# Stages between and after the attention layers, moved into the last 48 steps of the edge stages

### What does this kernel compute?

```python
def _gat_conv(x, W, att_src, att_dst, b, src, dst):
    n = x.shape[0]
    h = (x @ W).reshape(n, HEADS, HID)
    a_s = jnp.einsum('nhc,hc->nh', h, att_src)
    a_d = jnp.einsum('nhc,hc->nh', h, att_dst)
    e = jax.nn.leaky_relu(a_s[src] + a_d[dst], NEG_SLOPE)
    m = jax.ops.segment_max(e, dst, num_segments=n)
    ex = jnp.exp(e - m[dst])
    denom = jax.ops.segment_sum(ex, dst, num_segments=n)
    alpha = ex / denom[dst]
    msg = h[src] * alpha[:, :, None]
    out = jax.ops.segment_sum(msg, dst, num_segments=n)
    return out.reshape(n, HEADS * HID) + b
...
h = _gat_conv(x, W1, att_src1, att_dst1, b1, src, dst)
h = jax.nn.elu(h)
h = _gat_conv(h, W2, att_src2, att_dst2, b2, src, dst)
h = jax.nn.elu(h)
return h
...
x = x + _L1_gnn_ref(h, ...)
return x
```

### What does the change do?

`gat_between` and `gat_out` are gone as stages. Their work on block k is issued in `gat_edges` itself, by a pipeline whose step d runs behind edge step 416 + d, with 12 to 15 further steps after the last edge step: own edge in step k + 6, division in k + 7, negative part and exponential in k + 8, ELU in k + 9; then in the first layer transposition in k + 10, its copy to SBUF in k + 11, the product in k + 12, its evacuation in k + 13 and the store in k + 14, and in the second layer the residual in k + 10 and the store in k + 11.

The operations differ in part. The own edge is added by four operations of VectorE for each block, one a head, before the division (before: one on GpSimd and one on VectorE). The division is on VectorE in both layers (before: four operations of ScalarE in `gat_out`). The bias comes in through a third product on TensorE, and ScalarE evacuates the result with three copies (before: two on ScalarE and an addition on VectorE). Buffers are fewer: the product has one PSUM bank (before four), the transposed block one copy in SBUF (before eight). In the last 48 steps the sums of the edges turn through three PSUM banks, not four. The second layer's weights are loaded and prepared at the start of the first edge stage.

```diff
@@ -209,10 +209,8 @@
         phase(nc, s, prepare, a)
         phase(nc, s, conv_edges, a)
         phase(nc, s, conv_to_gat, a)
-        phase(nc, s, gat_edges, s.h_rows[0])
-        phase(nc, s, gat_between, a)
-        phase(nc, s, gat_edges, s.h_rows[1])
-        phase(nc, s, gat_out, a, out)
+        phase(nc, s, gat_edges, s.h_rows[0], NextRows, a)
+        phase(nc, s, gat_edges, s.h_rows[1], Output, out)
 
...
@@ -1229,13 +1230,21 @@
     heads = lambda t: t.rearrange("p (h s) -> p h s", h=HEADS)
     at0 = lambda t: heads(t)[:, :, 0]
     ps = s.ps
-    bank = [0, 1, 6, 7]
+    banks = lambda pair: (0, 1, 6, 7)[pair % 4] if pair < PAIRS else (0, 1, 6)[pair % 3]
+    user_of = [None] * STEPS
+    latest = {}
+    for pair in range(STEPS):
+        user_of[pair] = latest.get(banks(pair))
+        latest[banks(pair)] = pair
     WIDE = 8 * PARTS
     looked = [ps[:, b, 0:HALF * WIDE] for b in (2, 4)]
-    scT, scale_ps, max_ps, row_ps = ps[:, 3, 0:P], ps[:, 3, P:P + HEADS], ps[:, 5, 0:P], ps[0:1, 5, P:2 * P]
+    max_ps, row_ps, scT, scale_ps = ps[:, 5, 0:P], ps[0:1, 5, P:2 * P], ps[:, 5, 2 * P:3 * P], ps[:, 5, 3 * P:3 * P + HEADS]
     ADDS = STEPS_IN + 1
+    z_after = lambda pair: pair // STEPS_IN * ADDS + pair % STEPS_IN + 2
     CHAINED = 13
     last_group = SCORED_GROUPS - 1
+    final = final_of(nc, s, given, h_rows, z_ok, z_after, part, room)
+    assert o[0] <= BLOCKS * FEAT
 
     with nc.Block() as block:
...
                             falls(g + 1, 1 - u)
...
             group(last_group - 1, (last_group - 1) % 2, more=False)
-            group(last_group, last_group % 2, final=True)
+            group(last_group, last_group % 2, ends_here=True)
...
+            for d in range(STEPS - PAIRS, final.LAST):
+                final.scalar(act, d)
 
         @block.tensor
...
@@ -1377,30 +1392,33 @@
                 pair = g * STEPS_IN + q
                 pe.wait_ge(msg_ok, pair + 1)
                 pe.wait_ge(sel_ok, pair + 1)
-                if not (isinstance(g, int) and g == 0 and q < 4):
-                    pe.wait_ge(z_ok, g * ADDS + 1 + q - 3 if q >= 4 else (g - 1) * ADDS + 1 + q - 3 + STEPS_IN)
+                if user_of[pair] is not None:
+                    pe.wait_ge(z_ok, z_after(user_of[pair]))
                 for k in range(2):
-                    last = t.matmul(ps[:, bank[q % 4], 0:ROW], sel[:, q % SELS, k, :], ring[:, u * SCORED + 2 * q + k, :], start=(k == 0), stop=(k == 1))
+                    last = t.matmul(ps[:, banks(pair), 0:ROW], sel[:, q % SELS, k, :], ring[:, u * SCORED + 2 * q + k, :], start=(k == 0), stop=(k == 1))
                 last.then_inc(agg_ok, 1)
 
-            def group(g, u, final=False):
...
                         for piece in {9: (scans, carry, maxima), 12: (edges,), 14: (fallen,)}.get(q, ()):
                             piece(g + 1, 1 - u)
+                    final.vector(dve, g * STEPS_IN + q - PAIRS)
+            final.vector_first(dve)
             step(v.tensor_copy(parts[:, :, 0, :], s.asd[:, :, :]))
             step(v.tensor_copy(wide, parts[:, :, 0, :]))
...
             dve.wait_ge(zero_ok, 1)
+            final.vector_start(dve)
             for i in range(2):
...
@@ -1544,267 +1565,267 @@
             run_all(last_group, 2, group)
             group(last_group, last_group % 2, True)
             add(last_group, STEPS_IN - 1)
-
-
-def own_shares(nc, s, exp_ok, sums_ok, room):
...
+class Final:
+
+    BATCH, OWNS = 4, 3
+
+    def __init__(self, nc, s, h_rows, z_ok, z_after, aux, old):
+        self.nc, self.s, self.h_rows, self.z_ok, self.z_after, self.aux, self.old = nc, s, h_rows, z_ok, z_after, aux, old
+        self.q = {n: s.sem(n) for n in "own_exp total_ok rec_ok join_ok x_ok neg_ok exp_ok in_ok".split()}
+        self.loaded = [s.sem("own_rows") for _ in range(self.OWNS)]
+        self.hself = aux(self.OWNS * ROW).rearrange("p (u f) -> p u f", u=self.OWNS)
+        self.own, self.rec = (aux(3 * self.BATCH * HEADS).rearrange("p (b k h) -> p b k h", b=3, h=HEADS) for _ in range(2))
+        self.ne = old[:, 0:2 * FEAT].rearrange("p (u f) -> p u f", u=2)
+        self.sums = s.sums.rearrange("p (k f) -> p k f", f=ROW)
...
+    def load_own(self, sp, k):
+        if k >= self.OWNS:
+            sp.wait_ge(self.q["join_ok"], k - self.OWNS + 1)
+        sp.dma_start(self.hself[:, k % self.OWNS, :], self.h_rows[k * P:(k + 1) * P, :]).then_inc(self.loaded[k % self.OWNS], 16)
+
+    def weigh_own(self, act, d):
+        if self.batch(d):
+            m, first, last = self.batch(d)
+            act.wait_ge(self.z_ok, self.z_after(last + PAIRS - 1))
+            if m >= 3:
+                act.wait_ge(self.q["join_ok"], (m - 2) * self.BATCH)
+            self.nc.scalar.activation(self.own[:, m % 3, 0:last - first + 1, :], self.sums[:, first:last + 1, SUMS:ROW], ACT.Exp,
+                                      scale=-1.0).then_inc(self.q["own_exp"], 1)
+
+    def invert(self, dve, d):
+        if self.batch(d):
+            m, first, last = self.batch(d)
+            v, n = self.nc.vector, last - first + 1
+            total = self.sums[:, first:last + 1, 0:SUMS].rearrange("p k (h f) -> p k h f", h=HEADS)[:, :, :, HID]
+            rec = self.rec[:, m % 3, 0:n, :]
+            dve.wait_ge(self.q["own_exp"], m + 1)
+            v.tensor_tensor(rec, total, self.own[:, m % 3, 0:n, :], ALU.add).then_inc(self.q["total_ok"], 1)
+            dve.wait_ge(self.q["total_ok"], m + 1)
+            v.reciprocal(rec, rec).then_inc(self.q["rec_ok"], 1)
+
+    def join(self, dve, k):
+        x, mine = self.heads_of(k), self.by_head(self.hself[:, k % self.OWNS, 0:SUMS])
+        m, at = k // self.BATCH % 3, k % self.BATCH
+        dve.wait_ge(self.loaded[k % self.OWNS], (k // self.OWNS + 1) * 16)
+        for h in range(HEADS):
+            last = self.nc.vector.scalar_tensor_tensor(x[:, h, 0:HID], mine[:, h, 0:HID], self.own[:, m, at, h:h + 1], x[:, h, 0:HID], ALU.mult, ALU.add)
+        last.then_inc(self.q["join_ok"], 1)
+
+    def divide(self, dve, k):
+        x = self.heads_of(k)[:, :, 0:HID]
+        dve.wait_ge(self.q["join_ok"], k + 1)
+        dve.wait_ge(self.q["rec_ok"], k // self.BATCH + 1)
+        rec = self.rec[:, k // self.BATCH % 3, k % self.BATCH, :].unsqueeze(2).broadcast_to([P, HEADS, HID])
+        self.nc.vector.tensor_tensor(x, x, rec, ALU.mult).then_inc(self.q["x_ok"], 1)
+
+    def negative(self, act, k):
+        act.wait_ge(self.q["x_ok"], k + 1)
+        if k >= 2:
+            act.wait_ge(self.q["in_ok"], k - 1)
+        self.nc.scalar.activation(self.by_head(self.ne[:, k % 2, :]), self.heads_of(k)[:, :, 0:HID], ACT.Relu, scale=-1.0).then_inc(self.q["neg_ok"], 1)
+
+    def exp(self, act, k):
+        act.wait_ge(self.q["neg_ok"], k + 1)
+        self.nc.scalar.activation(self.ne[:, k % 2, :], self.ne[:, k % 2, :], ACT.Exp, scale=-1.0).then_inc(self.q["exp_ok"], 1)
+
+    def elu(self, dve, k, to):
+        dve.wait_ge(self.q["exp_ok"], k + 1)
+        self.nc.vector.scalar_tensor_tensor(self.by_head(to), self.by_head(self.ne[:, k % 2, :]), -1.0, self.heads_of(k)[:, :, 0:HID],
+                                            ALU.add, ALU.max).then_inc(self.q["in_ok"], 1)
+
+
+class NextRows(Final):
+
+    LAST = BLOCKS + 14
+
+    def __init__(self, nc, s, a, *rest):
+        super().__init__(nc, s, *rest)
+        self.a = a
+        self.p = {n: s.sem(n) for n in "bias_ok hrow_one tr_ok tr_sb mm_ok mm_used wt att_z prep_t prep_sb prep_mm prep_ok".split()}
+        self.stored = [s.sem("h_stored") for _ in range(3)]
+        self.hrow = self.aux(3 * ROW).rearrange("p (u f) -> p u f", u=3)
+        self.hc = [s.w8[:, 544:544 + FEAT], self.aux(FEAT)]
+        self.hT = self.old[:, 2 * FEAT:3 * FEAT].rearrange("p (h n) -> p h n", h=2)
+        self.w = attention_weights(nc, s, a, "2", self.p, self.old[:, 0:512], s.w8[:, 0:544])
+        self.turned, self.rows = s.ps[:, 7, 0:FEAT], s.ps[:, 3, 0:264]
+
+    def sync_start(self, sp):
+        self.w.load(sp)
+        sp.dma_start(self.s.bias[:, :], self.a["b2"].rearrange("(o n) -> o n", o=1).broadcast_to([P, FEAT])).then_inc(self.p["bias_ok"], 16)
+
+    def sync(self, sp):
+        for k in range(self.OWNS):
+            self.load_own(sp, k)
+        for d in range(self.LAST):
+            if self.OWNS <= d - 4 < BLOCKS:
+                self.load_own(sp, d - 4)
+            k = d - 14
+            if 0 <= k < BLOCKS:
+                sp.wait_ge(self.p["mm_used"], k + 1)
+                sp.dma_start(self.s.h_rows[1][k * P:(k + 1) * P, :], self.hrow[:, k % 3, :]).then_inc(self.stored[k % 3], 16)
+        for u in range(3):
+            sp.wait_ge(self.stored[u], 16 * ((BLOCKS + 2 - u) // 3))
+
+    def tensor_start(self, pe):
+        self.w.multiply(pe)
+        pe.wait_ge(self.p["bias_ok"], 16)
+
+    def tensor(self, pe, d):
+        t, k = self.nc.tensor, d - 12
+        if 0 <= k < BLOCKS:
+            pe.wait_ge(self.p["tr_sb"], k + 1)
+            if k:
```

(247 more changed lines are left out.)

84 lines of the change are left out of this document (removed).

### What does the profiler show before the change?

How to read it: one execution, slowest core, us unless ns; L and a number is a source line. 1 busy time by engine, 2 the same in 40 slices (tenths; PEclk the granted TensorE clock), 3 DMA queues, 4 the chain that set the end, 5 groups by cost and what they waited for, 6 DMA issues and landing times. The chain is left out here.

```text
span 4397.3 us, 56934 instructions
## 1 busy us (share of the span) xinstructions
PE 2878.7 (65%) x11125; PEld 1784.8 (41%) x11125; DVE 3018.4 (69%) x8069; ACT 2570.1 (58%) x7845; POOL 2858.8 (65%) x2918
## 2 busy tenths in 40 slices
PE   4699999999999782555645545555355465555541
PEld 3344444444444472433433433333243343333331
DVE  7799999999999654655655656566465565555657
ACT  3599999999999542444434434434244344444448
POOL 2266666666666306777777777723777777777763
PEclk8799999999999996777777777778677777777875
DMA  5333333333333244445545455424444544545535
GB/s 165 103 98 98 98 98 97 98 97 98 97 98 98 80 132 140 142 130 143 142 131 142 135 138 142 130 63 128 131 142 130 143 138 134 143 131 142 141 102 177
DMA packets 274569, 540.55 MB, mean 123 GB/s; under 512 B 73156, under 2 KB 161983, under 8 KB 274240
## 3 DMA queue, kind: packets, MB, share of 16 engines
q0 software_dynamic: 134912, 376.36, 31.1%
q1 hardware_dynamic: 132308, 154.29, 11.2%
q10 hardware_dynamic: 7020, 6.40, 0.4%
HBM read 495.47 MB, written 41.31 MB: 122 GB/s over the span
## 5 line engine op out<-in xcount | busy, mean ns | idle before, releaser
L1248 POOL DMA_INDIRECT arena<-h_rows,idx x1856 | 1857.8, 1001 | 758.6 <-issue 526.2
L1383 PE MATMUL ps<-arena,z 128*128 128x264 f32 x3712 | 1191.0, 471 | 145.7 <-DVE arena L1495 145.6
L766 POOL DMA_INDIRECT arena<-y_rows,idx x928 | 902.6, 973 | 534.7 <-ACT arena L797 238.6
L1503 DVE TENSOR_TENSOR z<-ps,z 128x264 f32 x928 | 391.1, 421 | 911.0 <-PE ps L1383 905.7
L1383 PEld LDWEIGHTS ps<-arena,z 128*128 128x128 f32 x3712 | 785.4, 230 | 320.0 <-DVE arena L1495 195.9
L795 ACT ACTIVATE arena<-arena 128x128 f32<-128x128 f32 x2784 | 904.7, 389 | 8.8 <-DVE arena L887 1.6
L840 PE MATMUL ps<-arena 128*128 128x512 f32 x1856 | 872.7, 593 | 0.0
L1299 ACT ACTIVATE z<-iota,dst_x 128x128 f32<-128x128 f32 x1856 | 641.7, 393 | 26.2
L1495 DVE TENSOR_TENSOR arena<-arena,z 128x520 f32<-128x520 f32 x928 | 635.0, 685 | 0.0
L1362 PE MATMUL ps<-ident,z 128*128 128x128 f32 x58 | 27.5, 475 | 907.3 <-ACT z L1280 907.3
L1307 ACT ACTIVATE z<-z 128x256 f32<-128x256 f32 x928 | 380.3, 410 | 328.1 <-PE ps L1383 327.2
(11 more groups left out here) (231 smaller groups left out, 3210.0 us busy)
## 6 DMA issues: line engine op xcount, KB each, us to landing
z<-lo_rows SPq DMA_DIRECT2D x116, 512.0 KB
arena<-h_rows,idx POOLq DMA_INDIRECT x1856
arena<-y_rows,idx POOLq DMA_INDIRECT x928, 2.8
z<-seg_rows SPq DMA_DIRECT2D x232, 64.0 KB
h_rows<-arena SPq DMA_DIRECT2D x98, 132.0 KB, 1.8
arena<-h_rows SPq DMA_DIRECT2D x98, 132.0 KB, 2.8
arena<-res_rows SPq DMA_DIRECT2D x98, 128.0 KB, 2.8
arena<-in_ea_rows SPq DMA_DIRECT2D x464, 8.0 KB
```

The source lines that it names most:

```text
L766: pool.indirect_dma_start(out=ring[:, r, :], out_offset=None, in_=s.y_rows, in_offset=bass.IndirectOffsetOnAxis(ap=rows_of[:, u, n:n + 1], ...
L1248: pool.indirect_dma_start(out=ring[:, u * SCORED + n, :], out_offset=None, in_=h_rows, in_offset=bass.IndirectOffsetOnAxis(ap=s.idx[:, u, ...
L1383: last = t.matmul(ps[:, bank[q % 4], 0:ROW], sel[:, q % SELS, k, :], ring[:, u * SCORED + 2 * q + k, :], start=(k == 0), stop=(k == 1))
L1503: v.tensor_tensor(dst, ps[:, bank[q % 4], 0:ROW], dst, ALU.add).then_inc(z_ok, 1)
```

### What were the times without the change?

| | |
|---|---|
| time, median of 3 runs | 4402.29 us (4401.98 to 4402.72) |
| the profiled execution's own time | 4399.08 us |
| its span | 4397.3 us |
| VectorE busy | 3018.4 us (69%) |
| TensorE busy | 2878.7 us (65%) |
| GpSimd busy | 2858.8 us (65%) |
| ScalarE busy | 2570.1 us (58%) |
| mean granted TensorE clock | 0.828 |

### What did the forecast say?

VectorE was to bound the second layer's end (gain about 19 us), a single-buffer chain of ScalarE and TensorE the first's (loss about 20 us). These nearly cancel; with small stalls the forecast was 4405 us, range 4370 to 4445.

### What happened to the run time?

Change in run time: -0.35%.

The changed kernel takes 4385.76 us (median of 9 runs, 4382.88 to 4387.76) where the kernel before takes 4401.98 us in the same comparison (9 runs, 4398.15 to 4402.95). The ratio is 0.9965, with a 95% interval of 0.9955 to 0.9975: about 15 us faster. The profiled execution took 4388.52 us and has a span of 4386.5 us.

What follows compares the result with a forecast made beforehand.

Steps and rivals of the forecast that it cites:

- The mechanism of the second layer: Second layer's end: VectorE bounds it at 147 us against 166 before, a gain of about 19 us.
- VectorE's work: Second layer's end: output work adds 1.75 us a block, 86 us for 49, to VectorE's 51.5 us busy.
- the length of the first layer's chain: First layer's end: about 217 us with scores against 205 us before; with the final barrier, about 20 us lost.
- the closed loop: First layer's end: one PSUM bank and one transposed copy chain ScalarE evacuation, TensorE product and ScalarE copy; 4.6 us a step.
- The step with edge work: First layer's end, from d = 12: each step takes 4.6 us with hand-overs.
- ScalarE's part: First layer's end, each step: copies, negative and exponential about 1.8 us, plus 0.9 us for the edges.
- TensorE's six instructions: First layer's product: six matrix instructions at 0.29 us each, 1.7 us a step.
- The steps with edge work on ScalarE: First layer's end: 36 steps from d = 12, at 4.6 us each.
- The last 13 steps: End of the first layer, after the 36 steps from d = 12: 3.5 us each.
- The score work: First layer's end: scores included in the total of about 217 us, given 6 us of it.
- The allowance for stalls: Whole kernel: small stalls between in-order engines are likelier added than missed, so 4405 us, within 0.2% of before.
- The two parts: Second layer's gain of about 19 us and first layer's loss of about 20 us, said to nearly cancel.

### Why was the prediction wrong?

The prediction was 4405 us, a little slower than before, in a range of 4370 to 4445 us. The measured 4385.76 us lies in the range, but on the other side of the kernel before: the ratio is 0.9965 (0.9955 to 0.9975).

**The main cause of the outcome.** The change moves 234 us of stages (143 between the layers, 91 after them) into steps of the edge stages that had gaps of an engine only here and there, so nearly all of it comes back as longer steps: by the spans 9.8 us are gained in the second layer and 3.2 us in the first. With the second layer alone changed the kernel kept about 10 of its about 15 us. In the second layer the 91 us stage came back as 81 us of longer steps, because VectorE is full in them (138.7 us busy of 147). That it is VectorE was shown by a run that adds a node's own edge in one operation in place of four, with one head's weight for all: the second layer fell by 16.3 us. In the first layer the 143 us stage came back as 140 us, because a closed loop over a single PSUM bank sets the step, 4.22 us with no engine full: with two banks for the product the step fell to 3.25 us and the layer by 37.1 us.

**The mechanism of the second layer was right, its gain too large.** The prediction let VectorE pace the second layer's end. It had 147 us from the last but one wait for gathers to the end, in place of 166: 19 us gained. It was 155.5 us. VectorE's work was sized well: its busy time in the stretch rose by 87.3 us (51.5 to 138.7), where 86 had been added. A block costs about 1.9 us and not 1.75 (the four operations of 64 elements take 0.78 us together, the three of 256 elements 0.34 each, and sums and reciprocals, 0.43 us for four blocks, had been left out), but some of the first blocks' operations lie ahead of the stretch. What the sum lacked is VectorE's idle time, 8.3 us of the 147. Of it 4.5 us are one wait for ScalarE, which was itself held until the last group's gathers had landed: they were issued until 4281.6 us, in the kernel before until 4268.0. And 8.5 us pass from VectorE's last operation to the end, where 10 were kept for that and for the pipeline.

**The step that failed: the length of the first layer's chain.** The prediction named the closed loop (evacuation on ScalarE, product on TensorE, copy on ScalarE), and that was right: with the bias's product left out the step fell by 0.43 us, both with edge work and without, and with two PSUM banks for the product by 0.97 us, to 3.25 us. But it priced the loop at 4.6 us a step with edge work, 3.5 without, and at 217 us in all, which with the final barrier made a loss of 20 us; measured were 4.22, 3.34 and 193 us, and a gain of 3.2 us. The 24 us are made up as follows.

- The step with edge work: 0.38 us too long, 12 us in 31 steps. ScalarE's part was added up from whole durations, 2.7 us, where instructions back to back on one engine overlap, and takes 2.43: two selections of 0.39 us each take 0.68 us together, and the operation behind the 0.38 us copy starts 0.28 us after it. TensorE's six instructions were put at 1.7 us and take 1.55. The hand-overs are 0.25 us, not 0.2.
- The steps with edge work on ScalarE were counted as 36 and are 31, as ScalarE makes its selections four steps ahead: 6 us.
- The last 13 steps were put at 3.5 us; nine take 3.34 and the last four, with no negative part and exponential left, 2.5: 5 us.
- The score work had been given 6 us. It stretched five steps by 3.9 us in all, and one early product, at the lower granted clock (0.50), took 1.4 us more: 1 us.

Against the 24 us, the first product started at 2854.8 us and not at 2850; 2.2 us of that is the later start of the whole layer in this execution.

**The allowance for stalls.** The two parts nearly cancelled in the sum, and then "small stalls" were added. In the first layer's end there are few: with edge work and no score work nearly all steps are within 0.02 us of 4.22, and the error there came from summing durations and pointed the other way, 23 us. In the second layer's end stalls did come, the 8.3 us above, and the error was 9 us toward slower. That the time stayed within the range is partly luck: two errors of opposite sign.

### What carries over to other kernels?

Work moved into steps that already run is paid by whichever engine or loop is full there, so its gain is the old stage less what the steps grow by, to be worked out for each of the places: here 91 us of stage gave 10 and 143 gave 3. A pipeline over several engines with a single buffer between two of them can run at the sum around that loop and not at its busiest engine, as it did here: a second PSUM bank took 37 us out of the first layer, more than twice what the change itself had gained. When such a loop is priced from a trace, take the time from start to start of successive instructions, not their durations, and count for each engine which steps it still works in.

### What was not expected of the hardware?

With less work for TensorE the granted clock fell. With the bias's product left out, TensorE had run in steps of 3.79 and then 2.91 us; from 2992.3 us on the clock was at 0.50, and the same step took 3.88 us (columns: stretch, its length, busy us and instructions of PE, PEld, DVE, ACT and POOL, granted clock, DMA share, GB/s):

```profile
2985.00:2992.30 7.30, 5.01 (x21) 3.09 (x20) 4.29 (x16) 3.21 (x13) 0.00 (x0) 1.00 0.38 113
2992.30:2996.00 3.70, 2.76 (x6) 1.47 (x6) 1.80 (x8) 1.36 (x8) 0.00 (x0) 0.50 0.21 63
```

The changed kernel, whose TensorE has eight matrix instructions for each block in this place where this one has six, was granted 1.00 in it and took 3.34 us:

```profile
3000.00:3036.00 36.00, 22.88 (x96) 15.15 (x96) 15.64 (x60) 16.29 (x67) 0.00 (x0) 1.00 0.21 67
```

So a shorter loop came out slower in its last steps than the longer one. TensorE's busy share does not tell the two apart: 5.01 of 7.30 us (69%) just before the clock fell, 22.88 of 36 us (64%) where it stayed up. Why it fell is open.

The gathers themselves got longer where VectorE is full:

```profile
L1257 POOL DMA_INDIRECT arena<-h_rows,idx x90 | 106.0, 1178 | 27.4 <-issue 25.6 <-PE ps L1398 1.8
```

That mean is over the second layer's last 240 us. In the last stretch alone, after the last but one wait, 29 gathers took 43.6 us (1.50 us each), where the same 29 took 29.2 us (1.01 each) in the kernel before. That is why the last group came 13.6 us later and VectorE then waited 4.5 us. Single ones take up to 2.8 us:

```profile
4269.00 2.44 POOL L1257 DMA_INDIRECT arena<-h_rows,idx  x1 [0.30 <-issue]
```

Fourteen of the 29 took over 1.4 us, and each of these lies beside at least 0.6 us of the VectorE operation of 520 elements; none of the other fifteen lies beside more than 0.35 us of it. With the own edge added in one operation in place of four, ten were as long. The Trainium skill (SBUF — State Buffer, "SBUF: two separate sides") says that the descriptors of a transfer issued from GpSimd are made on GpSimd, and that GpSimd cannot write them while VectorE runs an operation in a two-port mode, which takes the SBUF port pair that the two share. The trace agrees only in that the long gathers lie beside one VectorE operation. In the kernel before, five of the last 29 gathers lie beside all of the same operation and took 0.95 us, no run shows the mode of that operation, and the small loads and stores of the output work lie beside the long gathers too. Which of them it is was not tried, and stays open.
